# Six middle batches of attention written out, with another order of set-up and table work

## The edit

The loop over batches 1 to 6 becomes a Python loop on every engine, so that every instruction is written out and every count is a constant. With it: the scatters go five to a middle batch (pairs 0 to 4) and two to the last, none in batch 0; the table's clears go one to a pair in pairs 1 to 5 of batch 0 instead of all in pair 0; the second pair's weights are issued ahead of the output tables' loads and store; the counters' first increments move from SyncE to TensorE; and the set-up has another order, with three buffers for the raw head weights instead of two, and the first tokens loaded behind the atoms.

```diff
-SCAT_B = ST // B
+SCAT_B = (ST + B - 2) // (B - 1)
-        rawq = [work[:, n * 2 * NT * D:...] ... for n in range(2)]
+        MOD_AT, MOD_NTH = (0, 1, 1, 0, 1, 0), (1, 1, 2, 2, 3, 3)
+        rawq = [... for a in (small[:, 3 * ST * E:3 * ST * E + 12 * P], work[:, 0:12 * P], turning[:, 0:3, :]...)]
-        atoms_sb = [small[0:NA, 3 * ST * E:3 * ST * E + NS // 2], work[0:NA, 2 * NT * D:3 * NT * D]]
+        atoms_sb = [work[0:NA, 2 * NT * D:3 * NT * D], work[0:NA, NT * D:2 * NT * D]]
 # SyncE, set-up
-            for name in counters:
-                sp.sem_inc(s[name], 1 + free.get(name, 0))
-            for stored in y_slot + o_slot + ow_slot:
-                sp.sem_inc(stored, 1)
...
             mod_part(0)
-            sp.dma_start(xin, x_t[0]).then_inc(s["x_in"], 16)
             sp.dma_start(wdraw, ...).then_inc(s["wd_in"], 16)
-            sp.dma_start(gate_sb[:, :, :], ...).then_inc(s["gates_out"], 16)
+            raw_heads(0)
             need(sp, "at_mm", 2)
             mod_part(1)
-            for g in range(2):
-                need(sp, "modT_mm", g + 1)
-                raw_heads(g)
-            for g in range(2):
-                store_heads(g)
-                raw_heads(g + 2)
+            need(sp, "at_mm", 3)
+            sp.dma_start(xin, x_t[0]).then_inc(s["x_in"], 16)
+            need(sp, "modT_mm", 1)
+            raw_heads(1)
+            need(sp, "wd_lo", 1)
+            raw_heads(2)
+            sp.dma_start(gate_sb[:, :, :], ...).then_inc(s["gates_out"], 16)
+            store_heads(0)
+            raw_heads(3)
+            need(sp, "modT_mm", 2)
+            mod_part(2)
...
+            store_heads(1)
+            mod_part(3)
             sp.wait_ge(set_slot[0], 16)
             pair_weights(0)
-            for g in range(2, 4):
-                store_heads(g)
-                mod_part(g)
+            store_heads(2)
             for g in range(4, 6):
                 need(sp, "modT_mm", g - 1)
                 mod_part(g)
+            store_heads(3)
 # SyncE, batch
                     pair = b * NPAIR + p
+                    if p == 0:
+                        done(sp, "q_mm", 2 * pair + 1)
+                        pair_weights(1)
                     if first:
                         for h in range(2 * p + 3, min(2 * p + 5, H)):
                             need(sp, "set_mm", 4 + h - 2)
                             raw_outs(h)
                         store_outs(p)
                     if p == 0:
-                        done(sp, "q_mm", 2 * pair + 1)
-                        pair_weights(1)
                         if not last:
                             need(sp, "h1_lo", b * KT + KT)
                             load_tokens(b + 1)
-                        if first:
-                            need(sp, "zero_set", 1)
-                            for k in range(KT + 1):
-                                clear_table(k)
...
+                    if first and 1 <= p <= KT + 1:
+                        need(sp, "zero_set", 1)
+                        clear_table(p - 1)
                     if p < NPAIR - 1 and not (last and p == NPAIR - 2):
                         done(sp, "q_mm", 2 * (pair + 1) + 1)
                         pair_weights((p + 2) % NPAIR)
 # on each of the five engines
             batch(0, True, False)
-            with sp.Fori(1, B - 1) as b:
+            for b in range(1, B - 1):
                 batch(b, False, False)
             batch(B - 1, False, True)
 # GpSimd, batch
-                    if p in (1, 2, 3, 7):
-                        n = b * SCAT_B + (p - 1 if p < 4 else 3)
-                        if p > 1 or not first:
+                    if p < (0 if first else 2 if last else SCAT_B):
+                        n = (b - 1) * SCAT_B + p
+                        if p > 0:
                             scattered(n - 1)
                         scatter(n)
+                    if p == NPAIR - 1 and not first and not last:
+                        scattered(b * SCAT_B - 1)
 # TensorE, set-up
+            for name in counters:
+                pe.sem_inc(s[name], 1 + free.get(name, 0))
+            for stored in y_slot + o_slot + ow_slot:
+                pe.sem_inc(stored, 1)
...
-            for half in range(2):
+            def entries(half):
...
             spread(0)
+            entries(0)
+            entries(1)
             spread(1)
             columns(0)
             match(0)
+            head_set(0)
+            match(1)
...
```

More of the change, by code:

```diff
@@ L123, in build @@
         xres, xin, acc = (work[:, n * NT * D:(n + 1) * NT * D].rearrange("p (t n) -> p t n", t=NT) for n in range(3))
-        rawq = [work[:, n * 2 * NT * D:n * 2 * NT * D + 12 * P].rearrange("p (a h n) -> p a h n", a=3, h=4) for n in range(2)]
         rawo = work[:, 0:3 * (L + D)].rearrange("p (u n) -> p u n", u=3)
@@ L135, in build @@
         wmb = [a.rearrange("p (k n) -> p k n", k=KT) for a in (work[:, 0:NT * D], work[:, 2 * NT * D:3 * NT * D])]
+        MOD_AT, MOD_NTH = (0, 1, 1, 0, 1, 0), (1, 1, 2, 2, 3, 3)
         eq = tmp[:, 2, :].rearrange("p (u a n) -> p u a n", u=2, a=2)
+        rawq = [a.rearrange("p (a h n) -> p a h n", a=3, h=4) for a in (small[:, 3 * ST * E:3 * ST * E + 12 * P], work[:, 0:12 * P], turning[:, 0:3, :].rearrange("p a n -> p (a n)"))]
         wdraw = turning[:, 0:3, :].rearrange("p a n -> p (a n)").rearrange("p (k g n) -> p k g n", k=KT, g=3)
@@ L246, in build @@
         mod_slot = [sem(f"mod_in{n}") for n in range(2)]
-        raw_slot = [sem(f"rawq_in{n}") for n in range(2)]
+        raw_slot = [sem(f"rawq_in{n}") for n in range(2)] + [s["wd_in"]]
         set_slot = [sem(f"set_out{n}") for n in range(2)]
@@ L314, in mod_part @@
             def mod_part(g):
-                sp.dma_start(wmb[g % 2], wmod_t[MOD_ORDER[g]]).then_inc(mod_slot[g % 2], 16)
+                sp.dma_start(wmb[MOD_AT[g]], wmod_t[MOD_ORDER[g]]).then_inc(mod_slot[MOD_AT[g]], 16)
             def raw_heads(g):
                 heads = slice(4 * g, 4 * g + 4)
-                sp.dma_start(rawq[g % 2][:, 0], wuq_t[heads].rearrange("h d l -> d h l")).then_inc(raw_slot[g % 2], 16)
-                sp.dma_start(rawq[g % 2][:, 1], wuk_t[heads].rearrange("h d l -> d h l")).then_inc(raw_slot[g % 2], 16)
-                sp.dma_start(rawq[g % 2][:, 2], wqr[heads].rearrange("h l n -> l h n")).then_inc(raw_slot[g % 2], 16)
+                sp.dma_start(rawq[g % 3][:, 0], wuq_t[heads].rearrange("h d l -> d h l")).then_inc(raw_slot[g % 3], 16)
+                sp.dma_start(rawq[g % 3][:, 1], wuk_t[heads].rearrange("h d l -> d h l")).then_inc(raw_slot[g % 3], 16)
+                sp.dma_start(rawq[g % 3][:, 2], wqr[heads].rearrange("h l n -> l h n")).then_inc(raw_slot[g % 3], 16)
             def store_heads(g):
@@ L332, in _ @@
             mod_part(0)
-            sp.dma_start(xin, x_t[0]).then_inc(s["x_in"], 16)
             sp.dma_start(wdraw, wd.rearrange("(k p) g n -> p k g n", p=P)).then_inc(s["wd_in"], 16)
-            sp.dma_start(gate_sb[:, :, :], gate.rearrange("(k p) e -> p k e", p=P)).then_inc(s["gates_out"], 16)
+            raw_heads(0)
             need(sp, "at_mm", 2)
             mod_part(1)
-            for g in range(2):
-                need(sp, "modT_mm", g + 1)
-                raw_heads(g)
-            for g in range(2):
-                store_heads(g)
-                raw_heads(g + 2)
+            need(sp, "at_mm", 3)
[4 more added lines that the diff above has]
+            raw_heads(2)
+            sp.dma_start(gate_sb[:, :, :], gate.rearrange("(k p) e -> p k e", p=P)).then_inc(s["gates_out"], 16)
+            store_heads(0)
+            raw_heads(3)
+            need(sp, "modT_mm", 2)
+            mod_part(2)
             def pair_weights(p):
@@ L363, in _ @@
                 mod_part(g)
-            need(sp, "modT_mm", 5)
+            store_heads(3)
+            need(sp, "modT_mm", 6)
             for h in range(3):
@@ L666, in _ @@
             batch(0, True, False)
-            with pool.Fori(1, B - 1) as b:
+            for b in range(1, B - 1):
                 batch(b, False, False)
@@ L735, in high_heads @@
             def high_heads(g):
-                act.wait_ge(raw_slot[g % 2], 48 * (g // 2) + 48)
+                act.wait_ge(raw_slot[g % 3], 48 * (g // 3) + 48 + (16 if g % 3 == 2 else 0))
                 if g >= 2:
@@ L741, in high_heads @@
                     copy(wstage[:, g % 2, 2 * m:2 * m + 2, 2, :].rearrange("p u (h n) -> p u h n", h=2),
-                         rawq[g % 2][:, 2, 2 * m:2 * m + 2, :].rearrange("p h (u n) -> p u h n", u=2), "set_hi")
+                         rawq[g % 3][:, 2, 2 * m:2 * m + 2, :].rearrange("p h (u n) -> p u h n", u=2), "set_hi")
                 need(act, "set_mm", g + 1)
@@ L857, in _ @@
             high_heads(0)
+            high_heads(1)
             high_token(0, 0)
             high_token(0, 1)
-            high_heads(1)
+            high_heads(2)
             high_token(0, 2)
             high_token(0, 3)
-            high_heads(2)
```

(57 more changed lines are left out.)

## What the kernel has to compute

```python
mod = (silu(c) @ wmod).reshape(8, 6, 1, -1)
sa, ca, ga, sb, cb, gb = (mod[:, n] for n in range(6))     # ga, gb: magnitude at least 0.25
h = layernorm(x) * (1 + ca) + sa
c_Q, c_KV = h @ W_DQ.T, h @ W_DKV.T                        # latents of 128
q = concat(heads(c_Q @ W_UQ.T), rope(heads(c_Q @ W_QR.T))) # 16 heads, 128 + 64
k = concat(heads(c_KV @ W_UK.T), rope(h @ W_KR.T))
v = heads(c_KV @ W_UV.T)
s = where(causal, clip(q @ k.T, -80, 80), -inf)
x = x + ga * (merge(softmax(s / sqrt(192)) @ v) @ W_O.T)
h = layernorm(x) * (1 + cb) + sb
# expert e: W plus 4096 entries at mask_idx, (softmax(eaw) @ atoms) * sigmoid(importance)
x = x + gb * (h @ W.T + top2_gated_sparse(h))
```

## Baseline

| | |
|---|---|
| median of the runs | 2140.73 us |
| the profiled execution's own time | 2133.35 us |
| its span in the profile | 2131.7 us |
| granted TensorE clock, mean | 0.919 of full |
| TensorE busy | 1833.0 us (86%) |
| VectorE busy | 1403.9 us (66%) |
| ScalarE busy | 977.8 us (46%) |
| GpSimd busy | 1014.8 us (48%) |
| instructions in the span | 30844 |
| instruction queue | 90 packets, 1.47 MB |

### One profiled run, no edit

How to read it: one execution, slowest core, us unless ns; L and a number is a source line. 1 busy time by engine, 2 the same in 40 slices (tenths; PEclk the granted TensorE clock), 3 DMA queues, 4 the chain that set the end, 5 groups by cost and what they waited for, 6 DMA issues and landing times.

```text
span 2131.7 us, 30844 instructions
## 1 busy us (share of the span) xinstructions
PE 1833.0 (86%) x8914; PEld 1513.0 (71%) x8914; DVE 1403.9 (66%) x2529; ACT 977.8 (46%) x1623; POOL 1014.8 (48%) x1124
## 2 busy tenths in 40 slices
PE   5667999999999999999989999999997778999850
PEld 5535777777778777777877777787886776887640
DVE  2435766787787678678767867877766677224446
ACT  0114555555555555555555555555563441333210
POOL 0003453567367446745745674574567212334434
PEclk9888999999999999999999999999998557999985
DMA  4546223214222322331242233123224542557877
GB/s 132 173 149 199 100 95 127 80 63 133 103 66 90 135 80 70 126 109 61 90 135 80 70 126 108 62 92 112 79 90 142 184 144 89 163 163 237 271 248 251
DMA packets 130090, 267.85 MB, mean 126 GB/s; under 512 B 15448, under 2 KB 40664, under 8 KB 129752
## 3 DMA queue, kind: packets, MB, share of 16 engines
q1 hardware_dynamic: 107648, 205.02, 28.3%
q0 software_dynamic: 22240, 60.44, 9.6%
HBM read 198.63 MB, written 66.79 MB: 125 GB/s over the span
## 4 chain that ended last, share of the span: by engine, by line
issue 31%; POOL 26%; PE 25%; DVE 6%; DMA 5%; ACT 3%; SPq 2%; POOLq 2%; DVEq 0%; ACTq 0%
POOL arena L561 7%; PE ps L922 5%; PE ps L924 5%; PE ps L923 5%; POOL turning L557 3%; POOL turning L577 3%; POOL turning L585 2%; PE ps L1271 2%; POOL work L610 2%; DMA work<-h_d,small 2%; DMA work<-pair_d,small 2%; POOL small L570 2%; PE ps L1306 1%; POOL table_d L526 1%; SPq L383 1%
## 5 line engine op out<-in xcount | busy, mean ns | idle before, releaser
L922 PE MATMUL ps<-arena 128*128 128x512 f32 (+1 forms) x1280 | 504.0, 394 | 61.1 <-DVE arena L1444 18.7
L923 PE MATMUL ps<-arena 128*128 128x512 f32 (+1 forms) x1280 | 481.7, 376 | 0.0
L924 PE MATMUL ps<-arena 128*128 128x512 f32 (+1 forms) x1280 | 480.7, 376 | 0.0
L561 POOL TENSOR_TENSOR arena<-small,arena 128x512 fp32r<-128x512 f32 x192 | 259.2, 1350 | 352.1 <-ACT small L769 352.1
L767 ACT ACTIVATE arena<-small 128x512 fp32r<-128x512 f32 x320 | 201.8, 631 | 476.1 <-DVE small L1457 475.4
L922 PEld LDWEIGHTS ps<-arena 128*128 128x128 f32 x1280 | 247.5, 193 | 133.1 <-issue 39.3
L924 PEld LDWEIGHTS ps<-arena 128*128 128x128 f32 x1280 | 246.4, 192 | 44.5
L923 PEld LDWEIGHTS ps<-arena 128*128 128x128 f32 x1280 | 247.6, 193 | 39.9 <-issue 3.4
L1457 DVE SCALAR_TENSOR_TENSOR small<-ps,con 128x512 f32<-128x512 f32 x320 | 218.9, 684 | 76.8 <-PE ps L1054 75.7
L723 ACT ACTIVATE arena<-ps 128x512 fp32r<-128x512 f32 x292 | 171.7, 591 | 180.3 <-PE ps L924 118.3
L1054 PE MATMUL ps<-arena 128*128 128x512 f32 (+1 forms) x768 | 215.1, 362 | 0.0
(11 more groups left out here) (229 smaller groups left out, 3473.0 us busy)
## 6 DMA issues: line engine op xcount, KB each, us to landing
arena<-head_o SPq DMA_DIRECT2D x56, 1024.0 KB, 4.8
hw<-head_w SPq DMA_DIRECT2D x64, 512.0 KB, 3.7
pair_d<-small SPq DMA_DIRECT2D x78, 256.0 KB, 2.2
work<-in_x SPq DMA_DIRECT2D x8, 1024.0 KB, 7.1
head_o<-arena SPq DMA_DIRECT2D x8, 1024.0 KB, 4.0
table_d<-zeros SPq DMA_DIRECT2D x4, 2048.0 KB, 16.4
work<-in_x POOLq DMA_DIRECT2D x8, 1024.0 KB, 6.3
x_d<-work SPq DMA_DIRECT2D x8, 1024.0 KB, 6.4
```

What stands on the lines that cost most here:

```text
L561: pool.tensor_tensor(prob[:, g, 1, :], expo[:, g, :], prob[:, g, 0, :].bitcast(F32), ALU.subtract).then_inc(s["e_lo_pool"], 1)
L922: pe.matmul(o, wgt(0), act_(0), start=first, stop=False, skip_group_check=held)
L923: pe.matmul(o, wgt(1), act_(0), start=False, stop=False, skip_group_check=held)
L924: return pe.matmul(o, wgt(0), act_(1), start=False, stop=last, skip_group_check=held)
```

## Timing with the edit

The kernel now needs 3.0% less time.

The changed kernel takes 2074.22 us (median of 4 runs, 2072.74 to 2077.75) against 2139.12 us; the ratio is 0.9702, 95% interval 0.9679 to 0.9725.

What follows compares the result with a forecast made beforehand. The prediction took TensorE to set the pace in the middle batches and weight transfers, twice, in the first. Terms of 20 + 5 + 8 + 6 + 2 = 41 us took 2140.7 to about 2100 us, 8 in 10 between 2074 and 2128.

Steps and rivals of the forecast that it cites:

- The queue in batch 0: Batch 0: pair weights leave SyncE's queue sooner with clears spread and second pair's weights ahead; 20 us waiting plus 5 us half-clock work.
- the 20 us of waiting: Up to 190 us: 20 of the 23.7 us that TensorE stands before pair weights were expected back.
- the 5 us of half-clock work: Batch 0: 5 us expected back from TensorE working at half clock while the next pair's weights are late.
- the 7.40 us that one issue lasted: SyncE in batch 0: a late clear holding its queue 7.40 us; a clear of some 7 us fits a 23 us pair.
- The set-up: Before batch 0: initial increments off SyncE and head sets moved ahead, together 8 us, bounded by the 17.9 us wait.
- the one long wait at the start: Early set-up: TensorE stands 17.9 us for the small softmax; taken as the bound on the 8 us gain.
- The feared delay from the first tokens loading later: Set-up: first tokens load after the atoms, perhaps delaying all batches 50 us, time about 2150 us; slower overall got 0.06.
- The middle batches: Written-out batches drop branches and register arithmetic, little of it on the path; 1 us per batch, 6 us, for cheaper waits.
- the hole behind a batch's start: Batch start: TensorE waits 2.58 us for VectorE's low part of a query, then half clock; expected to stay.
- The end: Last batch: the scatter ends earlier; 2 us allowed.

## Review

### Why the prediction was right in direction and too small

The kernel became 64.9 us faster where 41 us was forecast. The forecast time lay 26 us too high, and that the range held the result, by 0.2 us, is luck as much as judgement. Three causes carry the gain, each shown by putting it back by itself: the clears that no longer block the weights, the set-up's new order, and the loop written out.

- **The queue in batch 0: forecast 25 us, measured 21.4.** The mechanism held. In the kernel before, five clears of a table in a row held SyncE's queue for about 32 us and the next pair's weights left only behind them; with all clears back in the first pair, and the second pair's weights behind the store, batch 0 took 219.3 us again against 197.5. Of the two terms, the 20 us of waiting came out as 20.0 us less idle time of TensorE, the 5 us of half-clock work as only 1.4 us. Two details failed. I gave the order of the second pair's weights a share of the gain: with the clears alone put back, batch 0 took 218.3 us, so the clears do nearly all of it, and weights that come earlier only move the wait to the next pair. And I took the 7.40 us that one issue lasted for the price of a 2 MB clear. It was the fifth clear, a small one of 128 rows, held up behind the four; a clear that stands alone takes 0.5 to 0.6 us to issue.
- **The set-up: forecast 8 us, measured 19.5. This is the term that was most mis-sized.** I bounded it by the one long wait at the start (17.9 us), and that wait did not shrink: the increments that took SyncE 7 us now take TensorE's own sequencer from 0.8 to 17.8 us, and its first matmul starts behind them, at 18.0 us. The gain lay later, between 60 and 100 us, where TensorE was busy for 23.6 of 40 us at a granted clock of 0.85, much of the time behind loads that had been issued late; in the changed kernel it is busy for 36.1 of these 40 us. With the old order put back alone, batch 0 began at 131.6 us, 15.1 later; by difference the increments moved off SyncE are worth the other 4.4 us. The feared delay from the first tokens loading later did not come: batch 0 begins 19.5 us earlier.
- **The middle batches: forecast 6 us, measured 13.2, of which the written-out loop is worth more.** I said that little of the branch lies on the path, and took as proof that the hole behind a batch's start is also there where the loop is first entered. That hole did stay (TensorE waits 2.58 us in it before the change, 2.37 after it). But the branch back is not there: it lies about 35 us earlier, and it was in the trace under another heading, five waits of VectorE for nothing visible (17.8 us in all, at most 3.8) and a taken branch of 3.5 us on TensorE. The loop alone written out took 27.1 us off batches 1 to 6; the loop alone put back added 22.1. The scatters' new places, which I gave no price there, give 10 to 17 us of it back: in the changed kernel TensorE waits for GpSimd's sums 10.2 us in place of 4.5, and in four of the six batches, each about 3 us longer than the other two, its clock falls behind such a wait.
- **The end: forecast 2 us, measured 6.5 in the last batch and nothing behind it.** In the kernel before, the last scatter stood just ahead of the sums that TensorE waits for. The scatters' new places alone gave 3.4 us; the rest differs between runs with the same instructions in that stage (162.3 to 165.4 us).

Each part put back alone lost 25.3 us (the loop), 23.5 (the queue) and 23.6 (the set-up's order). Together that is 72.4 us, more than the 64.9 gained. Two things stand against it: the scatters' places, a part of the change that costs time, and some 9 us that the old set-up order lost outside the set-up, whose cause is open.

The main cause of the outcome is then no single part: the clears spread out in batch 0 (21.4 us with the weights' place), the set-up's order with the increments (19.5) and the written-out loop (19 to 27, less 10 to 17 for the scatters).

### What to carry to other kernels

A wait that occurs once less often than the loop has rounds, and is put down to nothing, points at the branch back: compare the last round of the loop with the others, since it has the same work and no branch back. Bulk transfers off the path can still decide when small ones on the path may leave, if they share an issuing queue, as the clears did here; one between two urgent loads did no harm. A set-up is priced by the stretches in which the main engine is thin, not by its longest wait. And work that is moved off one engine has a price on the engine that gets it.

### What the runs showed of the hardware

- A taken branch back cost TensorE's sequencer about 3.46 us (the median of six records, one of them the exit) and VectorE up to 3.8 us of idle time; the branch that left the loop cost 83 ns on TensorE and no gap on VectorE. The Trainium skill, "Advanced Engine Details and Errata", section "Control Flow Timing", gives about 108 ns for a compare-and-branch; the exit agrees in size, the taken branches here do not.
- The written-out program moved fewer bytes of instructions: the two instruction queues had 76 and 63 packets, 1.25 and 0.51 MB, against 90 and 112, 1.47 and 0.92 MB, and the span holds 27513 instructions against 30844:

```profile
span 2071.3 us, 27513 instructions
q8 instruction: 76, 1.25, 0.2%
q14 instruction: 63, 0.51, 0.1%
```

- A 2 MB clear took about 0.5 us to issue when it stood alone and 1.2 to 10.3 us (median 6.5, kernel before) when four followed each other; the small fifth one behind them took 7.4 us. The queue that issues is held.
- 104 increments of counters took SyncE from 1.5 to 8.0 us and TensorE's sequencer from 0.8 to 16.6 us, 63 and 153 ns from one to the next.
- The same instructions took 181.2 to 184.2 us in the six middle batches of one execution of the changed kernel. The four long ones have a stretch of 5 us at a granted clock of 0.68 to 0.71 behind a wait of about 1 us; in the two short ones the clock stays at 1.00 behind it. With the old scatter places, without this wait, they took 180.6 to 181.1.
